# Second attention layer: TensorE fills a quarter of every row tile's columns, where it filled half of the even tiles' columns

**Trace summary.** The page is one execution under the profiler, slowest core; times in us unless marked ns, Lnnn a source line. Parts: engine busy times, 40 slices in busy tenths (PEclk is TensorE's granted clock), DMA queues, the critical chain, the costliest instruction groups (busy, mean ns, idle before and its releaser), DMA issues. The chain is left out here.

```text
span 4996.8 us, 142039 instructions
## 1 busy us (share of the span) xinstructions
PE 4795.4 (96%) x46338; PEld 2758.1 (55%) x46338; DVE 4659.4 (93%) x6650; ACT 3709.5 (74%) x5774; POOL 1253.0 (25%) x5139
## 2 busy tenths in 40 slices
PE   3899999999999999999987999999999999999999
PEld 1444444444444444444444666666666666666666
DVE  5999999999999999999878999999999999999997
ACT  2555566666666666666525999999999999999998
POOL 1555555555555555555400000000000000000000
PEclk7999999999999999999998999999999999999999
DMA  9777755233533335232333111231114121142120
GB/s 267 171 167 168 165 129 109 63 81 65 112 68 74 73 71 110 67 81 64 70 140 117 59 75 58 110 99 61 72 57 151 57 76 57 73 135 75 57 74 25
DMA packets 307149, 474.92 MB, mean 95 GB/s; under 512 B 87392, under 2 KB 186208, under 8 KB 288656
## 3 DMA queue, kind: packets, MB, share of 16 engines
q1 hardware_dynamic: 307088, 474.18, 35.7%
HBM read 406.52 MB, written 67.57 MB: 95 GB/s over the span
## 5 line engine op out<-in xcount | busy, mean ns | idle before, releaser
L789 ACT ACTIVATE b_z<-b_z,b_nm 128x1024 f32<-128x1024 f32 x1024 | 1168.8, 1142 | 708.8 <-POOLq L584 708.8
L734 DVE CUSTOM_DVE_ANT_0 b_z<-b_s_ps,mask 128x1024 f32<-128x1024 f32 x1024 | 1206.2, 1213 | 102.5 <-PE b_s_ps L607 96.1
L1147 ACT ACTIVATE d_z<-d_z,d_nm 128x1024 f32<-128x1024 f32 x1024 | 1187.3, 1159 | 21.9 <-DVE d_nm L1095 21.9
L607 PE MATMUL b_s_ps<-b_k,b_q 64*32 64x512 f32 x16384 | 1040.7, 604 | 103.5 <-DVE b_mx L734 66.3
L1167 ACT ACTIVATE d_pt<-d_t_ps 128x1024 f32<-128x1024 f32 x1024 | 1053.4, 1029 | 40.9 <-PE d_t_ps L999 40.9
L999 PE MATMUL d_t_ps<-ident,d_z 128*128 128x128 f32 x8192 | 1015.7, 277 | 0.4 <-ACT d_pt L1167 0.4
L1015 PE MATMUL d_o_ps<-d_pt,v 128*64 128x256 f32 x8192 | 997.5, 385 | 0.3 <-ACT d_pt L1167 0.2
L999 PEld LDWEIGHTS d_t_ps<-ident,d_z 128*128 128x128 f32 x8192 | 885.7, 141 | 167.0 <-ACT d_z L1147 77.9
L744 DVE STREAM_TRANSPOSE b_z<-b_z 128x768 f32<-128x768 f32 x1024 | 938.7, 955 | 1.8 <-ACT b_z L789 1.8
L1067 DVE SCALAR_TENSOR_TENSOR d_z<-d_f_low,f,d_f_bc 128x2048 f32<-128x2048 f32 (+1 forms) x256 | 736.9, 2879 | 1.5 <-DMA d_f_low<-f 1.5
L1085 DVE CUSTOM_DVE_ANT_0 d_z<-d_z,mask 128x2048 f32<-128x2048 f32 (+1 forms) x256 | 721.4, 2818 | 0.2 <-DVE d_z L1067 0.2
(11 more groups left out here) (92 smaller groups left out, 3257.7 us busy)
## 6 DMA issues: line engine op xcount, KB each, us to landing
mask<-masks SPq DMA_DIRECT2D x128, 1024.0 KB, 6.7
mask<-masks SPq DMA_DIRECT2D x384, 256.0 KB, 6.8
b_adj<-in_adj SPq DMA_DIRECT2D x128, 512.0 KB, 9.1
masks<-mask SPq DMA_DIRECT2D x128, 256.0 KB, 4.1
b_q<-queries SPq DMA_DIRECT2D x256, 64.0 KB, 2.6
d_f_bc<-f SPq DMA_DIRECT2D x8, 2048.0 KB, 7.1
d_f_low<-f SPq DMA_DIRECT2D x8, 1536.0 KB, 10.8
b_k<-in_x2t SPq DMA_DIRECT2D x16, 512.0 KB, 7.4
```

The source lines that it names most:

```text
L607: mm = pe.matmul(s_ps[32 * i:32 * i + 32, bank + j, :], q_sb[DH * j:DH * j + DH, h2, 32 * g:32 * g + 32], k_sb[DH * j:DH * j + DH, h2, i, ...
L734: nc.vector.tensor_tensor_reduce(out=z[:, sl, g, :], in0=s_ps[:, bank:bank + 2, :].rearrange("p b n -> p (b n)"), in1=mask[:, slot, g, :], ...
L789: nc.scalar.activation(z[:, sl, g, :], z[:, sl, g, :], ACT.Exp, bias=nm[:, sl, g:g + 1], accum_out=rs[:, sl, g:g + 1]).then_inc(s["exp"], 1)
L1147: nc.scalar.activation(zc, zc, ACT.Exp, bias=nm[:, v8:v8 + 1], accum_out=rs[:, v8, e:e + 1]).then_inc(s["exp"], 1)
```

**Timings so far.**

| what | before |
|---|---|
| median of 3 runs | 5000.19 us (4998.08 to 5001.81) |
| the profiled execution: time / span | 4998.68 us / 4996.8 us |
| busy over the span: PE, DVE, ACT | 96%, 93%, 74% |
| second layer's main stretch, 3000 to 4900 us | idle of DVE before its adds from `s_ps`: 52.3 us in 316 instructions |
| one-input `leaky` (L1064), 2048 / 1024 columns | 1282 ns / 750 ns each |
| ACT busy, 4000 to 4500 us | 466.80 us |

**Reference program.**

```python
def _L1_gnn_ref(node_matrix, adjacency_matrix, W, a):       # 4096 nodes, 8 heads of 64
    h = jnp.einsum('nf,kfp->knp', node_matrix, W)
    f1 = jnp.einsum('knp,kp->kn', h, a_src)
    f2 = jnp.einsum('knp,kp->kn', h, a_dst)
    e = jax.nn.leaky_relu(f2[:, :, None] + f1[:, None, :], negative_slope=ALPHA)
    e = jnp.where(adjacency_matrix[None, :, :] > 0, e, NEG_INF)
    att = jax.nn.softmax(e, axis=-1)
    out = jnp.einsum('knm,kmp->knp', att, h)
    return jnp.transpose(out, (1, 0, 2)).reshape(N, K * FP)
```

**Patch.** Every tile now gets 1024 filled columns. TensorE makes two fills per unit where it made three; the second fill of the even tile goes. DVE's instructions for an even tile become those of an odd one: a one-input `leaky` and an add from PSUM over 1024 columns, a two-input `leaky` and an add of the mask over 3072. DVE's count per unit falls by one addition, and in its order `leaky(u, 5, 0)` now stands before the last addition of tile 4.

```diff
-    M_UNIT = 5
+    M_UNIT = 4
...
-        mx = sb("mx", [P, 8, 3], F32)
+        mx = sb("mx", [P, 8, 2], F32)
...
-        parts = sb("parts", [35, 2, HALF], BF16)
+        parts = sb("parts", [35, 2, QTR], BF16)
...
-            def fill(u, c, k):
+            def fill(u, c):
...
-                if k == 0:
-                    pe.wait_ge(part_in[h2], (u.at(1, c // 2) // UP) * 32 + 32)
-                    mask_wait(pe, u, c)
-                if k or u.fixed is None or 2 * u.fixed + c > 0:
-                    pe.wait_ge(s["masked"], masked_count(u, c, 0) + 1 if k else
-                               masked_count(u, c - 1, 1 if c % 2 else 0) + 1)
+                pe.wait_ge(part_in[h2], (u.at(1, c // 2) // UP) * 32 + 32)
+                mask_wait(pe, u, c)
+                if u.fixed is None or 2 * u.fixed + c > 0:
+                    pe.wait_ge(s["masked"], u.at(M_UNIT, 2 * c - 1))
...
             def body(u):
                 for b0 in range(0, BLK, 4):
-                    if b0 == 0:
-                        fill(u, 2, 1)
                     if b0 == 4:
-                        fill(u, 3, 0)
+                        fill(u, 3)
                     for b in range(b0, b0 + 4):
                         turn(u, b)
                     if b0 == 8:
-                        fill(u, 4, 0)
+                        fill(u, 4)
...
-                first = QTR if c % 2 else HALF
...
-                    dve.wait_ge(s["turned"], u.at(BLK, BLK * ((c - 4) // 2) + (BLK if k else BLK * first // N)))
+                    dve.wait_ge(s["turned"], u.at(BLK, BLK * ((c - 4) // 2) + (BLK if k else BLK // 4)))
...
-                quarters = 1 if c % 2 else 2
...
-                if k == quarters:
+                if k:
                     mask_wait(dve, u, c)
-                    cols, add = slice(k * QTR, N), mask[:, mslot, k * QTR:]
+                    cols, add = slice(QTR, N), mask[:, mslot, QTR:]
                 else:
-                    dve.wait_ge(s["filled"], u.at(6, 6 * (c // 2) + 4 * (c % 2) + 2 * k + 2))
-                    cols, add = slice(k * QTR, (k + 1) * QTR), s_ps[:].rearrange("p b n -> p (b n)")
+                    dve.wait_ge(s["filled"], u.at(4, 2 * c + 2))
+                    cols, add = slice(0, QTR), s_ps[:].rearrange("p b n -> p (b n)")
...
                 add_up(u)
                 masked_part(u, 4, 0)
                 leaky(u, 4, 1)
+                leaky(u, 5, 0)
                 masked_part(u, 4, 1)
-                leaky(u, 5, 0)
-                masked_part(u, 4, 2)
```

More of the change, by code:

```diff
@@ L893, in load_head @@
                     sp.wait_ge(s["leaky"], 2 * (last + 1))
-                    sp.wait_ge(s["filled"], 3 * (last + 1))
+                    sp.wait_ge(s["filled"], 2 * (last + 1))
                 k = 2 * p + h2
                 for row in (0, 32):
-                    sp.dma_start(parts[row:row + 3, h2, :], part_dram[:, k, :HALF]).then_inc(part_in[h2], 16)
+                    sp.dma_start(parts[row:row + 3, h2, :], part_dram[:, k, :QTR]).then_inc(part_in[h2], 16)
                 sp.dma_start(f_bc[:, h2, :], f_dram[0, k:k + 1, :].to_broadcast([P, N])).then_inc(key_in[h2], 16)
@@ L959, in mask_wait @@
             eng.wait_ge(mask_in[2 * (w % 8 // 4) + w % 2], u.loop * 4 + 16 * (w // 8 + 1))
-        def masked_count(u, c, k):
-            return u.at(M_UNIT, 5 * (c // 2) + 3 * (c % 2) + k)
         @block.tensor
         def _(pe):
-            def fill(u, c, k):
+            def fill(u, c):
                 if not u.has_tile(c):
@@ L973, in fill @@
                 h2, mslot = (w // 2) % 2, 2 * (w // 4) + w % 2
-                if k == 0:
-                    pe.wait_ge(part_in[h2], (u.at(1, c // 2) // UP) * 32 + 32)
-                    mask_wait(pe, u, c)
-                if k or u.fixed is None or 2 * u.fixed + c > 0:
-                    pe.wait_ge(s["masked"], masked_count(u, c, 0) + 1 if k else
-                               masked_count(u, c - 1, 1 if c % 2 else 0) + 1)
+                pe.wait_ge(part_in[h2], (u.at(1, c // 2) // UP) * 32 + 32)
+                mask_wait(pe, u, c)
+                if u.fixed is None or 2 * u.fixed + c > 0:
+                    pe.wait_ge(s["masked"], u.at(M_UNIT, 2 * c - 1))
                 for i in range(2):
-                    cols = slice((2 * k + i) * 512, (2 * k + i + 1) * 512)
-                    pe.matmul(s_ps[:, i, :], ident16[:], mask[:, mslot, cols], start=True, stop=False)
+                    pe.matmul(s_ps[:, i, :], ident16[:], mask[:, mslot, i * 512:(i + 1) * 512], start=True, stop=False)
                 for i in range(2):
-                    cols = slice((2 * k + i) * 512, (2 * k + i + 1) * 512)
                     row = 32 * i
-                    pe.matmul(s_ps[:, i, :], ones16[row:row + 3, :], parts[row:row + 3, h2, cols],
+                    pe.matmul(s_ps[:, i, :], ones16[row:row + 3, :], parts[row:row + 3, h2, i * 512:(i + 1) * 512],
                               start=False, stop=True).then_inc(s["filled"], 1)
@@ L1057, in leaky @@
                 h2 = (v8 // 2) % 2
-                first = QTR if c % 2 else HALF
                 dve.wait_ge(low_in[h2] if k else key_in[h2], (u.at(1, c // 2) // UP) * 16 + 16)
                 if u.fixed is None or 2 * u.fixed + c >= 4:
-                    dve.wait_ge(s["turned"], u.at(BLK, BLK * ((c - 4) // 2) + (BLK if k else BLK * first // N)))
+                    dve.wait_ge(s["turned"], u.at(BLK, BLK * ((c - 4) // 2) + (BLK if k else BLK // 4)))
                 dve.sem_inc(s["passed_dve"], 1)
                 if k == 0:
-                    nc.vector.tensor_scalar(z[:, v8 % 4, :first], f_bc[:, h2, :first], 1.0 - ALPHA, f2_of(u, c),
+                    nc.vector.tensor_scalar(z[:, v8 % 4, :QTR], f_bc[:, h2, :QTR], 1.0 - ALPHA, f2_of(u, c),
                                             ALU.mult, ALU.max).then_inc(s["leaky"], 1)
                 else:
-                    nc.vector.scalar_tensor_tensor(out=z[:, v8 % 4, first:], in0=f_low[:, h2, first - QTR:],
-                                                   scalar=f2_of(u, c), in1=f_bc[:, h2, first:], op0=ALU.add,
+                    nc.vector.scalar_tensor_tensor(out=z[:, v8 % 4, QTR:], in0=f_low[:, h2, :],
+                                                   scalar=f2_of(u, c), in1=f_bc[:, h2, QTR:], op0=ALU.add,
                                                    op1=ALU.max).then_inc(s["leaky"], 1)
@@ L1075, in masked_part @@
                 mslot = 2 * (v8 // 4) + v8 % 2
-                quarters = 1 if c % 2 else 2
-                dve.wait_ge(s["leaky"], u.at(4, 2 * c + (2 if k == quarters else 1)))
-                if k == quarters:
+                dve.wait_ge(s["leaky"], u.at(4, 2 * c + k + 1))
+                if k:
                     mask_wait(dve, u, c)
-                    cols, add = slice(k * QTR, N), mask[:, mslot, k * QTR:]
+                    cols, add = slice(QTR, N), mask[:, mslot, QTR:]
                 else:
-                    dve.wait_ge(s["filled"], u.at(6, 6 * (c // 2) + 4 * (c % 2) + 2 * k + 2))
-                    cols, add = slice(k * QTR, (k + 1) * QTR), s_ps[:].rearrange("p b n -> p (b n)")
+                    dve.wait_ge(s["filled"], u.at(4, 2 * c + 2))
+                    cols, add = slice(0, QTR), s_ps[:].rearrange("p b n -> p (b n)")
                 dve.sem_inc(s["passed_dve"], 1)
@@ L1092, in maximum @@
                 v8 = (2 * u.j + c) % 8
-                n = 2 if c % 2 else 3
-                dve.wait_ge(s["masked"], masked_count(u, c, n))
-                nc.vector.tensor_reduce(nm[:, v8:v8 + 1], mx[:, v8, :n], AX.X, ALU.max,
+                dve.wait_ge(s["masked"], u.at(M_UNIT, 2 * c + 2))
+                nc.vector.tensor_reduce(nm[:, v8:v8 + 1], mx[:, v8, :], AX.X, ALU.max,
                                         negate=True).then_inc(s["max"], 1)
```

**Outcome.** The kernel needs nearly the same time, 0.27% less.

| what | before | after |
|---|---|---|
| median of 9 runs | 5003.30 us (4998.08 to 5007.19) | 4988.65 us (4986.26 to 4996.88) |
| ratio to before, 95% interval | 1 | 0.9973 (0.9963 to 0.9983) |
| the profiled execution: time / span | 4998.68 / 4996.8 us | 4987.53 / 4985.7 us |
| busy over the span: PE, DVE, ACT | 96%, 93%, 74% | 95%, 94%, 74% |

The kernel is faster by 0.27%: the medians lie 14.65 us apart, the two profiled spans 11.1 us.

A forecast was written before the change was run, and what follows sets the result against it. TensorE bounds the second layer at 18.01 us a unit, then DVE at 17.41 + 0.44 = 17.85; over 128 units 20 us less, with 4 to 5 us left for gaps, gives 4984 us, range 4973 to 5002.

The forecast's parts named there:

- TensorE was the limit before, and a fill costs it 0.86 us: Second layer: TensorE sets the 18.01 us unit; removing one of three fills lowers its need by 0.86 to about 17.15 us.
- DVE becomes the limit: Second layer after the change: DVE needs 17.85 us a unit, above TensorE's 17.15 and ACT's 16.8.
- The change gives DVE 0.44 us more a unit: Even tile: new DVE instructions take 7.51 us for 7.13, 0.38 more; with one overlapping hand-over fewer, 0.44.
- The sum, 17.85 us a unit, and 4 to 5 us for gaps: Second layer: DVE's 17.41 + 0.44 us a unit saves 20 us over 128 units, less 4 to 5 for gaps.
- The way to the slower side: DVE keeps waiting 0.3 us a unit, for a fill or through ACT's order: 18.15 us, kernel 5018; slower's chance 0.13.

**Why the prediction was right.**

A unit is one head by two row tiles, 128 in the layer; a fill is TensorE's writing of the mask and the key terms of 1024 columns into PSUM. The main cause of the measured gain is that the layer's limit moved from TensorE to DVE, which needs almost as long: a unit went from 18.02 to 17.92 us, and 0.10 us times 128 units is 12.8 us of the 14.65 between the medians.

**TensorE was the limit before, and a fill costs it 0.86 us.** The prediction took TensorE's need down from 18.01 to 17.15 us a unit. That holds. With the removed fill put back into the new kernel as dead work and nothing else changed, the time returned to 5004.06 us beside 5004.36 for the kernel before. With DVE shortened so far that TensorE set the pace again, a unit took 17.17 us, so TensorE's need fell by 0.85 us.

**DVE becomes the limit.** That holds too. In the new kernel DVE is busy 496.67 of 500 us and waits for no fill; TensorE and ACT wait for it. Taking 1.07 us of mask additions a unit from it cut the time to 4896.58 us.

**The change gives DVE 0.44 us more a unit.** The direction holds, the size was a little short. With the old DVE instructions and TensorE relieved of nearly the whole fill, a unit took 17.44 us; with the new DVE instructions it takes 17.92. DVE's growth is 0.48 us. Of the 75 us that the lighter TensorE alone brings (4929.68 us for 5004.36), DVE's longer instructions take back about 61 (0.48 us times 128), which leaves the gain seen.

The rows show why. For 1024 columns, the one-input `leaky` grows by 532 ns (1282 less 750) and the addition from PSUM starts 1.14 us before what follows it. Over SBUF the two-input `leaky` grows by 1062 ns (3410 less 2348) and the mask addition by 1068 (3352 less 2284). The quarter that TensorE no longer fills costs DVE about 2.13 us instead of 1.67, 0.46 more. The Trainium skill, in "VectorE: DVE Perf Modes", section "Mode 2×_2P — use both read ports for one tensor", says that an fp32 operation with one tensor and a scalar gets twice the rate of one with two tensors; the trace agrees, 532 ns for 1062. Another 0.02 us lies in front of the row sums: their start follows that of the row maximum by 0.11 us with the old instructions and by 0.13 on average with the new ones, by 0.21 in every fourth unit. What delays them there isn't shown.

**The sum, 17.85 us a unit, and 4 to 5 us for gaps.** The growth is the term that was off. The prediction added it to DVE's busy time, 17.41 us, and the 4 to 5 us allow some 0.035 us a unit. These two meet the old need of 17.44 us, partly by luck: with TensorE relieved, DVE is busy only 17.34 us a unit (497.00 of 500 us) and the short gaps take 0.10. Before, the instruction that waited for its fill could not overlap the one ahead of it. The step with that wait took 2.79 us from start to start, and 2.21 with TensorE relieved, so the wait cost 0.57 us where the profile names 0.50. The growth of 0.48 for 0.44 had no allowance, and 0.04 us are 5 us over 128 units. The units gained 13 us where 16 were forecast. The median came out at 4988.65 us, 4.65 above the 4984 forecast; 3.11 of that is the kernel before, whose median was 5000.19 us in three runs and 5003.30 in nine.

**The way to the slower side did not come.** The prediction gave 5018 us for a kernel in which DVE keeps a wait of 0.3 us a unit, for a fill or through ACT's fixed order. DVE waits for no fill in the new kernel. ACT's fixed order doesn't hold it up either: ACT is busy 469.77 of 500 us, has room, and now waits 0.73 us a unit for DVE's row maximum.

**What to carry to other kernels.**

When two engines are within a few per cent of each other, as here (500.00 and 483.28 of 500 us busy), moving work from the busier to the other pays only down to the second engine's new need; price the receiving engine first. Here 0.86 us taken from TensorE cost DVE 0.48, and DVE had 0.58 us to spare, so 0.10 remained. Read an engine's need from the starts of its instructions, step by step and without the waits, not from its busy time: short gaps between dependent instructions stay when the engine becomes the limit, and a wait can be longer than the profile names, since the overlap with the instruction ahead is lost as well.

**What the runs showed of the hardware.**

DVE instructions that don't need the result right ahead of them overlap a little at the hand-over: 3.41 us long, the two-input `leaky` is followed 3.33 us after its start. Short ones that do need it don't. The reciprocal of the row sums starts 0.04 us after the row sums have ended, and the product that uses it 0.04 us after the reciprocal. With them, the six short instructions at the end of a tile pair take 1.02 us of a unit.

A wait about as long as this overlap leaves no wait to read in the profile: with the removed fill put back, an addition of DVE from PSUM came 0.09 us later in each unit, and no wait for a fill was listed.

A busy TensorE can look idle through lost records: with the removed fill put back it set the pace at 18.02 us a unit and yet showed 494.10 of 500 us busy, with 3946 matmuls recorded beside 3998 weight loads. At 144 matmuls a unit the weight loads gave the right count.
